# Graph layer: one fp32 table of normalised rows, and fp32 one-hot sums, in place of two fp16 halves

## The edit

The table holds each row once, in fp32 (again 1 KB a row). ScalarE normalises the loaded rows in place in SBUF, and they are stored from there; the copy of the high half on ScalarE and the subtraction on VectorE are gone. Five buffers hold the loads in place of three, and a buffer is loaded again when its store has landed. The one-hot matrices of gathered chunks are fp32, eight of them in place of 17, and a chunk's sum is two fp32 matmuls in place of four fp16 ones. The turning of a tile's own rows goes the same way. The branch for edge lists that don't fit (not taken here) is changed to match.

```diff
+    OH = 8
-    XB = 3
+    XB = 5
-    ONEHOT_GROUPS = [(0, 6), (6, 12), (12, 17)]
-    table = nc.dram_tensor("h_table", (N, 2 * D), fp16, kind="Internal").ap()
+    table = nc.dram_tensor("h_table", (N, D), fp32, kind="Internal").ap()
-        rows = sb("rows", [P, NB, 2 * D], fp16)
-        onehot = sb("onehot", [P, K, P], fp16)
+        rows = sb("rows", [P, NB, D], fp32)
+        onehot = sb("onehot", [P, OH, P], fp32)
...
                 if i >= XB:
-                    sp.wait_ge(s_norm, i - XB + 1)
+                    sp.wait_ge(s_tab[i % XB], 16 * (i // XB))
...
-                act.wait_ge(s_split, i + 1)
-                act.dma_start(table_group(i), tg[0:n, i % 2, 0:g, :]).then_inc(s_tab[i % 2], 16)
+                act.wait_ge(s_norm, i + 1)
+                act.dma_start(table_group(i), xg[0:n, i % XB, 0:g, :]).then_inc(s_tab[i % XB], 16)
...
-                if i >= 2:
-                    act.wait_ge(s_split, i - 1)
                 for j in range(g):
-                    last = nc.scalar.activation(hp[0:n, b, j, :], xg[0:n, i % XB, j, :], ACT.Relu,
+                    last = nc.scalar.activation(xg[0:n, i % XB, j, :], xg[0:n, i % XB, j, :], ACT.Relu,
                                                 bias=shift[0:n, b, j:j + 1], scale=rstd[0:n, b, j:j + 1])
                 last.then_inc(s_norm, 1)
-                act.wait_ge(s_norm, i + 1)
-                if i >= 2:
-                    act.wait_ge(s_tab[b], 16 * (i // 2))
-                nc.scalar.copy(tg[0:n, b, 0:g, 0:D], hp[0:n, b, 0:g, :]).then_inc(s_hi, 1)
-                if i >= 1:
-                    store_group(i - 1)
-            store_group(LN_GROUPS)
+                store_group(i)
...
-            def split(i):
-                n, g = group_rows(i)
-                b = i % 2
-                dve.wait_ge(s_hi, i + 1)
-                nc.vector.tensor_tensor(tg[0:n, b, 0:g, D:2 * D], hp[0:n, b, 0:g, :], tg[0:n, b, 0:g, 0:D],
-                                        ALU.subtract).then_inc(s_split, 1)
...
-                    nc.vector.tensor_scalar(onehot[:, c % K, :], lane[:, :], slot[:, c:c + 1], None, ALU.is_equal
+                    nc.vector.tensor_scalar(onehot[:, c % OH, :], lane[:, :], slot[:, c:c + 1], None, ALU.is_equal
                                             ).then_inc(onehot_ready, 1)
...
-                    if c + K < E_CHUNKS:
-                        make_onehot(c + K)
+                    if c + OH < E_CHUNKS:
+                        make_onehot(c + OH)
...
-                    for part in range(2):
-                        last = nc.tensor.matmul(ps_hT[:, h * P:(h + 1) * P],
-                                                own[:, b, part * D + h * P:part * D + (h + 1) * P], ident[:, :],
-                                                start=(part == 0), stop=(part == 1))
+                    last = nc.tensor.matmul(ps_hT[:, h * P:(h + 1) * P], own[:, b, h * P:(h + 1) * P], ident[:, :],
+                                            start=True, stop=True)
...
-                    for a, b in ONEHOT_GROUPS:
-                        if k == a:
-                            pe.wait_ge(onehot_ready, gathers_before(min(K * s + b, E_CHUNKS)))
+                    if c % 2 == 0:
+                        pe.wait_ge(onehot_ready, gathers_before(min(c + 2, E_CHUNKS)))
...
-                            for part in range(2):
-                                last = nc.tensor.matmul(sum_of(c)[:, h * P:(h + 1) * P],
-                                                        rows[:, q % NB, part * D + h * P:part * D + (h + 1) * P],
-                                                        onehot[:, k, :], start=(part == 0), stop=(part == 1))
+                            last = nc.tensor.matmul(sum_of(c)[:, h * P:(h + 1) * P],
+                                                    rows[:, q % NB, h * P:(h + 1) * P], onehot[:, c % OH, :],
+                                                    start=True, stop=True)
```

More of the change, by code:

```diff
@@ L90, in relational_graph_layer @@
         lane = sb("lane", [P, P], fp16)
-        ident = sb("ident", [P, P], fp16)
+        ident = sb("ident", [P, P], fp32)
         index_now = sb("index_now", [P, 1], i32)
-        rows = sb("rows", [P, NB, 2 * D], fp16)
-        onehot = sb("onehot", [P, K, P], fp16)
+        rows = sb("rows", [P, NB, D], fp32)
+        onehot = sb("onehot", [P, OH, P], fp32)
         raw_onehot = sb("raw_onehot", [P, P], fp32)
@@ L99, in relational_graph_layer @@
         bias_b = sb("bias_b", [P, D], fp32)
-        own = sb("own", [P, 2, 2 * D], fp16)
+        own = sb("own", [P, 2, D], fp32)
         own_x = sb("own_x", [P, 2, D], fp32)
@@ L111, in relational_graph_layer @@
         xg = room[:, 0:XG].rearrange("p (b g d) -> p b g d", b=XB, g=G)
-        tg = room[:, XG:XG + 2 * G * D].bitcast(fp16).rearrange("p (b g d) -> p b g d", b=2, g=G)
         ring = room[:, 0:HR * (SPAN + W)].rearrange("p (m n) -> p m n", m=HR)
         stage = room[:, HR * (SPAN + W):].rearrange("p (m n) -> p m n", m=HR)
-        rows_room = rows[:, :, :].rearrange("p k d -> p (k d)").bitcast(fp32)
+        rows_room = rows[:, :, :].rearrange("p k d -> p (k d)")
         dst_i = rows_room[:, 0:C].bitcast(i32)
@@ L123, in relational_graph_layer @@
         tile_sums = raw[:, 0:G, :]
-        ident32 = raw[:, G, 0:P]
+        ident32 = ident[:, :]
         before = raw[:, G, P:2 * P]
@@ L131, in relational_graph_layer @@
         masked = raw[:, G + 2, P:2 * P]
-        same = raw[:, G + 3, 0:P // 2].bitcast(fp16)
+        same = raw[:, G + 3, 0:P]
         chunk_sum = raw[:, G + 4, :]
@@ L141, in relational_graph_layer @@
         ps_hT = psum[:, 7, :]
-        hp = psum[:, :, :].rearrange("p (b g) (j d) -> p b (g j) d", b=2, j=2)
         last_out = [sums[(E_CHUNKS + i) % NSUM] for i in range(2)]
@@ L154, in relational_graph_layer @@
         s_norm = sem("rows_scaled")
-        s_hi = sem("high_ready")
-        s_split = sem("split_ready")
-        s_tab = [sem(f"table_stored{i}") for i in range(2)]
+        s_tab = [sem(f"table_stored{i}") for i in range(XB)]
         s_nodes = sem("edges_nodes_loaded")
@@ L221, in table_group @@
             return table[0:P * J].rearrange("(p j) d -> p j d", j=J)[:, bass.ds(i * G, G), :]
-        TAB_DONE = [16 * ((LN_GROUPS + 2) // 2), 16 * ((LN_GROUPS + 1) // 2)]
+        TAB_DONE = [16 * ((LN_GROUPS + XB - b) // XB) for b in range(XB)]
         def pass_gate(engine, passed):
@@ L270, in _ @@
                     sp.dma_start(src_i[:, FIRST_SOURCES:], src[:, FIRST_SOURCES:]).then_inc(s_src[1], 16)
-                if i == XB - 1:
+                if i == 2:
                     sp.dma_start(dst_i, dst).then_inc(s_nodes, 16)
@@ L276, in _ @@
                     sp.dma_start(type_i, etype).then_inc(s_types, 16)
-            for b in range(2):
+            for b in range(XB):
                 sp.wait_ge(s_tab[b], TAB_DONE[b])
@@ L393, in _ @@
                     pool.wait_ge(s_raw[g], 16 * G)
-                nc.gpsimd.memset(ident32, 0.0).then_inc(s_const, 1)
                 nc.gpsimd.memset(before, 1.0).then_inc(s_const, 1)
@@ L397, in _ @@
                                allow_small_or_imprecise_dtypes=True).then_inc(s_const, 1)
-                pool.wait_ge(s_const, 6)
-                nc.gpsimd.affine_select(out=ident32, in_=ident32, compare_op=ALU.not_equal, fill=1.0,
-                                        base=0, pattern=[[-1, P]], channel_multiplier=1).then_inc(s_const, 1)
+                pool.wait_ge(s_const, 5)
                 nc.gpsimd.affine_select(out=before, in_=before, compare_op=ALU.is_gt, fill=0.0,
@@ L502, in _ @@
             with act.If(unfit < 1):
-                for b in range(2):
+                for b in range(XB):
                     act.wait_ge(s_tab[b], TAB_DONE[b])
-                act.wait_ge(s_split, LN_GROUPS + 1)
                 for a, b in ((0, 2 * P), (2 * P, SPAN)):
@@ L643, in _ @@
                 scales(i)
-                if i >= 1:
-                    split(i - 1)
                 if i in pieces:
                     pieces[i]()
-            split(LN_GROUPS)
             judge()
@@ L760, in _ @@
                 dve.wait_ge(s_const, 3)
-                for c in range(K):
+                for c in range(OH):
                     make_onehot(c)
-                dve.wait_ge(s_tab[0], TAB_DONE[0])
-                dve.wait_ge(s_tab[1], TAB_DONE[1])
+                for b in range(XB):
+                    dve.wait_ge(s_tab[b], TAB_DONE[b])
                 nc.vector.memset(ring[:, :, SPAN:SPAN + W], 0.0).then_inc(spill_cleared, 1)
@@ L780, in _ @@
                 dve.wait_ge(s_w, 16 * (2 * H + 1))
-                dve.wait_ge(s_const, 8)
+                dve.wait_ge(s_const, 6)
                 general_chunk(0)
@@ L884, in general_chunk @@
                 pe.wait_ge(g_rows, 16 * (c + 1))
-                nc.tensor.matmul(ps_out[:, 0:D], same, rows[:, 0, 0:D], start=True, stop=False)
```

(8 more changed lines are left out.)

## The program it belongs to

```python
h = jnp.maximum(_layernorm(x, axis=-1), 0.0)          # x: 12500 x 256, fp32
hx = jnp.einsum('ni,rio->rno', h, weight)             # 8 relations, 256 x 256 each
msg = hx[edge_type, src]                              # 212500 edges, sorted by dst
agg = jax.ops.segment_sum(msg, dst, num_segments=12500)
out = x + agg * 0.5 ** 0.5 + h_bias + (h @ loop_weight) * 0.5 ** 0.5
```

## Where the time went without the edit

| what | value |
|---|---|
| time, median of 3 runs | 2538.06 us (2528.53 to 2538.19) |
| profiled execution: time / span | 2537.06 us / 2535.3 us |
| TensorE busy | 1646.4 us (65%) |
| VectorE busy | 1199.0 us (47%) |
| ScalarE busy | 527.7 us (21%) |
| GpSimd busy | 1577.8 us (62%) |
| mean granted TensorE clock | 0.805 |
| first gather from the table issued at | 203.22 us |
| DMA | 289.93 MB, mean 114 GB/s |

### Profiler output for the unedited kernel

The page is one execution under the profiler, slowest core; times in us unless marked ns, Lnnn a source line. Parts: engine busy times, 40 slices in busy tenths (PEclk is TensorE's granted clock), DMA queues, the critical chain, the costliest instruction groups (busy, mean ns, idle before and its releaser), DMA issues. The chain is left out here.

```text
span 2535.3 us, 33850 instructions
## 1 busy us (share of the span) xinstructions
PE 1646.4 (65%) x10566; PEld 1276.3 (50%) x10566; DVE 1199.0 (47%) x4138; ACT 527.7 (21%) x525; POOL 1577.8 (62%) x1669
## 2 busy tenths in 40 slices
PE   0002676776776777677677667767766766776777
PEld 0001455555555555555555555555555655555556
DVE  4263454454454454444454454454544544444443
ACT  3161121121121121111121121121121221211111
POOL 7705666666666666666666666666666666666662
PEclk9997777877877887787787778778778777877878
DMA  7544333333333333333333333333333333333332
GB/s 282 170 179 148 99 106 106 107 109 110 101 110 109 103 109 108 108 105 108 110 101 110 111 100 110 107 107 108 107 110 100 111 109 101 110 107 106 107 108 59
DMA packets 129118, 289.93 MB, mean 114 GB/s; under 512 B 31934, under 2 KB 71866, under 8 KB 125870
## 3 DMA queue, kind: packets, MB, share of 16 engines
q0 software_dynamic: 79728, 217.82, 29.7%
q1 hardware_dynamic: 47378, 57.13, 7.1%
q10 hardware_dynamic: 1836, 12.80, 1.2%
HBM read 262.02 MB, written 25.60 MB: 113 GB/s over the span
## 5 line engine op out<-in xcount | busy, mean ns | idle before, releaser
L379 POOL DMA_INDIRECT rows<-h_table,src_i x1565 | 1485.1, 949 | 888.1 <-issue 493.7
L721 DVE TENSOR_TENSOR room<-room,psum 128x256 f32 x1661 | 698.4, 420 | 1201.3 <-PE psum L866 743.3
L827 PE MATMUL psum<-w_sb,room 128*128 128x256 f32 x3072 | 1075.4, 468 | 168.5 <-ACT room L472 83.3
L866 PE MATMUL psum<-onehot,rows 128*128 128x128 f16 x6260 | 720.2, 247 | 519.8 <-issue 256.1
L866 PEld LDWEIGHTS psum<-onehot,rows 128*128 128x128 f16 x6260 | 534.7, 111 | 786.7 <-issue 637.8
L827 PEld LDWEIGHTS psum<-w_sb,room 128*128 128x128 f32 x3072 | 623.7, 231 | 261.3 <-issue 103.1
L472 ACT COPY room<-room 128x2048 f32<-128x2048 f32 x96 | 182.2, 1898 | 1699.9 <-DVE room L721 1699.9
L657 DVE TENSOR_SCALAR onehot<-lane,base_i 128x128 f16<-128x128 f16 x1565 | 397.6, 255 | 1.8 <-issue 1.8
L474 ACT COPY room<-zeros 128x2048 f32<-128x2048 f32 x96 | 182.3, 1899 | 3.1
L910 PE MATMUL psum<-unfit_p,ones 128*1 128x4 f32 x2 | 0.2, 166 | 192.3 <-DVE room L584 192.3
L832 PE MATMUL psum<-w_sb,own_hT 128*128 128x256 f32 x384 | 119.7, 394 | 0.0
(11 more groups left out here) (49 smaller groups left out, 340.1 us busy)
## 6 DMA issues: line engine op xcount, KB each, us to landing
rows<-h_table,src_i POOLq DMA_INDIRECT x1565
own<-h_table SPq DMA_DIRECT2D x97, 128.0 KB
own_x<-x SPq DMA_DIRECT2D x97, 128.0 KB
out<-result SPq DMA_DIRECT2D x97, 128.0 KB
room<-x SPq DMA_DIRECT2D x12, 1024.0 KB
h_table<-room ACTq DMA_DIRECT2D x12, 1024.0 KB
w_sb<-weight SPq DMA_DIRECT2D x2, 1024.0 KB
raw<-x,src_i POOLq DMA_INDIRECT x96
```

The costliest lines, as they stand in the source:

```text
L379: nc.gpsimd.indirect_dma_start(out=rows[:, q % NB, :], out_offset=None, in_=table[:, :], in_offset=bass.IndirectOffsetOnAxis(ap=src_i[:, c ...
L721: nc.vector.tensor_tensor(window, window, sum_of(c).rearrange("p (a w) -> p a w", w=W), ALU.add).then_inc(added, 1)
L827: nc.tensor.matmul(ps_out[:, 0:D], stage[:, m, :], w_sb[:, h, r, :], start=(m == 0), stop=False)
L866: last = nc.tensor.matmul(sum_of(c)[:, h * P:(h + 1) * P], rows[:, q % NB, part * D + h * P:part * D + (h + 1) * P], onehot[:, k, :], star ...
```

## Forecast, written ahead of the run

The prediction took VectorE to pace the main stage's steps, with TensorE's dearer sums mostly hidden in its waits. From 2538 us, less 40 (table stage), plus 35 (sums) and 47 (one-hots), it forecast 2580 us, range 2490 to 2700.

## Measured

The kernel now needs 0.58% less time.

| | before | after |
|---|---|---|
| time, median (range) | 2537.96 us (2528.53 to 2540.61, 10 runs) | 2520.5 us (2516.6 to 2524.55, 10 runs) |
| span of the profiled execution | 2535.3 us | 2516.1 us |
| first gather from the table issued at | 203.22 us | 182.88 us |
| first to last table gather | 2293.6 us | 2292.6 us |
| last gather to the end | 38.5 us | 40.6 us |

The changed kernel takes 0.9942 of the time (95% interval 0.9928 to 0.9956): it is faster by about 0.6%. The three stretches add up to the difference of the spans: 20.3 us less before the first table gather, 1.0 us less while the gathers run, 2.1 us more after the last, 19.2 us in all.

What follows compares the result with a forecast made beforehand.

Steps and rivals of the forecast that it cites:

- The table stage gives 40 us: In the first 203 us, dropping ScalarE's casts (22.4 us) and about as much again in waits saves 40 us.
- VectorE paces the steps, so that longer one-hots cost 47 us: Main stage: fp32 one-hots take 0.28 us in place of 0.25 on VectorE, times 1565 chunks, adding 47 us.
- TensorE's doubled sums mostly hide, and 35 us of them show: Main stage: 344 us more TensorE work mostly fits into its waits for PSUM banks; 35 us charged where slack doesn't suffice.
- GpSimd's side doesn't change: Main stage: bytes and issues of the gathers stay the same; no time was charged.
- The strongest other way, 2495 us: VectorE's stalls swallow the longer one-hots, TensorE's slack holds in every step, only the first stage shows: about 2495 us.
- Another granted clock: Denser TensorE work could be granted another clock than the 0.8 of before, in either direction; no size given.

## Afterwards

### Why the prediction was wrong

The main cause of the measured outcome: the table stage is 20.3 us shorter (its first gather is issued at 182.9 in place of 203.2 us), and the main stage, where the change costs TensorE 204.5 us and VectorE 47 us more busy time, keeps its length (2292.6 against 2293.6 us from the first gather to the last), because GpSimd's gathers set its pace. With the table stage changed alone the kernel took 2519.8 us, with the sums changed alone 2534.1 us, against 2538 before and 2520.5 with both; with only 20 of the 1565 gathers left in, a step of the main stage fell from 23.5 us to 14.1 us with the old sums and 15.9 us with the new.

I predicted 2580 us, slower; 2520.5 us was measured, faster. Point by point:

- *The table stage gives 40 us.* Right in kind, but twice what was measured: it gave 20.3 us. I took the 22.4 us of ScalarE's casts and as much again in waits. With the passes out and three buffers kept, the median went down by 9 us only; VectorE then waits 4 us and more a group for loads late in the stage. The two further buffers give the rest. The wait for the last stores didn't shrink: some 9.5 to 10 us lie between the last one's issue and the first gather, before and after.
- *VectorE paces the steps, so that longer one-hots cost 47 us.* This is the step that failed, and it turned the sign: without this term my sum would have been 2533 us, faster than before. The one-hots did become longer by 50 us, and it cost nothing, since VectorE isn't the pace. Its waits of 2.25 us, which I had read as stalls of its own because the sums' records had ended long before, are waits for TensorE's count: sums reach VectorE 4.8 us (median) after the end of their records. With only 20 gathers in the changed kernel this lag is 0.14 us, and the step is 15.9 us in place of 23.5: without gathers beside them, TensorE and VectorE need 7.6 us a step less than they are given.
- *TensorE's doubled sums mostly hide, and 35 us of them show.* The slack was there, and none of the 35 us showed: with the sums changed alone the ratio to the kernel before is 0.9995 (0.9982 to 1.0009). Without gathers they, and the longer one-hots, cost 179 us.
- *GpSimd's side doesn't change.* True, and it was the answer, which I passed over. Sixteen issues of 1.254 us are 20.1 us of a 23.5 us step, and two pauses, 3.4 us, are the rest, the same before and after to about 0.01 us.
- *The strongest other way, 2495 us*, had the right form: only the first stage shows. It put this down to stalls of VectorE's own, where the gathers were the reason, and it was too low by 25 us, 20 of them the same overestimate of the table stage.
- *Another granted clock.* It came, 0.901 in place of 0.805, and I had put no price on it.

How the gathers pace it: while GpSimd issues gathers without a pause, TensorE's sums come through late. With all gathers issued but none past the first 12 awaited by a sum, 137 of 1661 sums got through until the last gather, and the kernel took 3829 us. In the real kernel GpSimd may run only 20 gathers ahead, and it stops when the sums lag too far; in that pause the sums held up come through almost at once, and it goes on. The trace shows the flush: of the 692 times that the count of sums rose within 0.15 us of its last rise in the changed kernel, 689 stand in a pause of GpSimd or within 0.3 us of its end. The step is thus GpSimd's own issue time and the pauses that it needs, and the added work of TensorE and VectorE fitted in. That gathers hold up TensorE is shown. Whether it is GpSimd's work on them or the packets, and by which path, is open: no run separates the two. Open too is what fixes a pause at its length, since no run changed how far GpSimd may run ahead. The higher granted clock (0.901 against 0.805) came with a TensorE that was busy for 74% of the span in place of 65%, and with it the products by the weights took 180 us less busy time. A balance of dearer sums against a faster clock isn't the reason for the unchanged main stage: without the gathers TensorE and VectorE get through a step in 14.1 us with the old sums and 15.9 us with the new, both well under 23.5 us.

### What to carry to other kernels

Before pricing more work on an engine, take the engine's wait away in thought and ask who is left: an engine that issues steadily, with only short pauses, can be the pace even at 62% busy. The timeline alone doesn't prove it, since work and idle time of every engine add up to the step. A run with the suspected stream cut off costs little, and gives both the true step of the others and the price of the change where it shows. And the end of a matmul's record doesn't say when its count is seen: pair producers and consumers by number, and look at the lag.

### What the runs showed of the hardware

- A gather stream from GpSimd slows TensorE even where no data are shared: one TensorE instruction about every 1.4 us, near the spacing of the gathers, and 302.4 us for each of six steps in a row in place of 15.9 us. A ring of buffers that makes GpSimd wait need not be only a loss: the kernel whose gathers never waited for sums took 3829 us, the one with pauses 2520.5 us.
- Held sums come through in a row: in GpSimd's pauses the count of sums rises several times in a row, 0.06 to 0.10 us apart, in the pause shown for four sums whose records had ended 1.3 us apart. Matmuls end in order according to the Trainium skill (TensorE: Matmul & The Clock Gate, "The cost: per-tile semaphore tail"), which also says that their increments follow one another. The trace agrees on the second; no run here shows the first.
- In place, fp32 activations into SBUF take 587 ns as recorded against 552 ns into PSUM, and fp32 one-hots 286 ns against 255 ns for fp16.
